# Another slot for one stage of the first tile, and another order of the last steps

### Which function is being tuned?

```python
h = tokens(x)                                  # 64 x 92 x 128, a linear map of 16x32 patches, stride 8
h = h + attention(layernorm(h))                # 8 heads of 16, softmax over 92 keys
xn = layernorm(h)
q = (xn @ W_q).reshape(b, n, 2, 8, 64)         # two halves of keys, 8 heads
sim = einsum('pbnhd,hkpd->pbnhk', q, keys)     # 64 scores for each half and head
sx, ix = top_k(sim[0], 16)
sy, iy = top_k(sim[1], 16)
all_scores = sx[..., :, None] + sy[..., None, :]       # 16 x 16
scores, pk_idx = top_k(all_scores, 16)
w_down, w_up = down_embed[pk_idx], up_embed[pk_idx]
g = softmax(scores) * gelu(einsum('bnd,bnhkd->bnhk', xn, w_down))
out = h + einsum('bnhk,bnhkd->bnd', g, w_up)
```

### What does the change do?

In the plan of VectorE's blocks the second stage of tile 0 may begin at the earliest three units after the end of its first stage, where it was two; the rule of the other tiles stays. At the end TensorE's warming matmuls are 9, not 12; both halves of `last_heads` come ahead of the transposition of tile 44; tile 45's output matmul comes ahead of tile 44's. `last_weights` multiplies in one operation for each head (eight in all) where it used two operations for each half. VectorE copies the output of tile 45, SyncE stores it, and the store of tile 44 is issued by ScalarE.

```diff
--- before.py
+++ after.py
@@ -94,7 +94,7 @@
         credit = min(credit + (EARLY_RATE if j < EARLY_SLOTS else rate), 8.0)
         while len(BLOCKS) < len(todo) and credit >= 1:
             what, t, i = todo[len(BLOCKS)]
-            if what == "first" and j < done[t] or what == "second" and j < ended[t] + 2:
+            if what == "first" and j < done[t] or what == "second" and j < ended[t] + (3 if t == 0 else 2):
                 credit = 0.0
                 break
             BLOCKS.append((what, t, i))
@@ -303,7 +303,6 @@
         wsum4 = sb("wsum4", [128, TS, 4, NC])
         wsum2 = sb("wsum2", [128, TS, 2, NC])
         wsum1 = sb("wsum1", [128, TS, NC])
-        lsel = sb("lsel", [128, HEADS, NC])
         lnorm = sb("lnorm", [128, HEADS, NC])
         gel = sb("gel", [128, GSLOTS, NC])
         gelT = sb("gelT", [128, 3, 128])
@@ -374,6 +373,7 @@
         gelT_ps, gelT_ready, last_ps, last_norm = sem("gelT_ps"), sem("gelT_ready"), sem("last_ps"), sem("last_norm")
         u_ready, pair_u, last_u = sem("u_ready"), sem("pair_u"), sem("last_u")
         pair_ps = sem("pair_ps")
+        last_out_ps, last_out, stored_last = sem("last_out_ps"), sem("last_out"), sem("stored_last")
         uT_ps, uT_ready = sem("uT_ps"), sem("uT_ready")
         out_ps, out_ready = sem("out_ps"), sem("out_ready")
         stored = [sem(f"stored{i}") for i in range(2)]
@@ -389,10 +389,6 @@
 
         def gslots(k):
             return slice(LATE[k][0] % GSLOTS, LATE[k][-1] % GSLOTS + 1)
-
-        def out_slot(k):
-
-            return 2 if k == len(LATE) - 1 else 0
 
         def xslot(t):
             return XS * (SET_OF[t] % XSETS) + t - SETS[SET_OF[t]][0]
@@ -414,7 +410,7 @@
                 tiles = LATE[k]
                 sp.wait_ge(out_ready, k + 1)
                 rows = out_rows[128 * tiles[0]:128 * (tiles[-1] + 1), :].rearrange("(t p) d -> p t d", p=128)
-                sp.dma_start(rows, out_sb[k % 2][:, out_slot(k):out_slot(k) + len(tiles), :]).then_inc(stored[k % 2], 16)
+                sp.dma_start(rows, out_sb[k % 2][:, 0:len(tiles), :]).then_inc(stored[k % 2], 16)
 
             def place_q(g):
                 n = NB
@@ -445,10 +441,12 @@
                     store(k)
                 if pos % 8 == 1 and DVE_FRONT <= pos // 8 + 1 < GROUPS:
                     place_q(pos // 8 + 1)
-            for k in range(PAIR, len(LATE)):
-                store(k)
+            store(PAIR)
+            sp.wait_ge(last_out, 1)
+            sp.dma_start(out_rows[128 * (NT - 1):128 * NT, :], out_sb[PAIR % 2][:, 2, :]).then_inc(stored_last, 16)
             for i in range(2):
-                sp.wait_ge(stored[i], 16 * len(range(i, len(LATE), 2)))
+                sp.wait_ge(stored[i], 16 * len(range(i, PAIR + 1, 2)))
+            sp.wait_ge(stored_last, 32)
 
         @block.tensor
         def _(pe):
@@ -654,22 +652,22 @@
 
             def last_outs():
 
-                for i in range(12):
+                for i in range(9):
                     pe.wait_ge(top_done, 8 * (NT - 2) + i + 1)
                     keep_warm(FB, 256)
                 pair_heads()
                 last_heads(0)
+                last_heads(1)
                 pe.wait_ge(u_ready, PAIR + 1)
                 tr(FB[:, 0:128], u[:, (NT - 2) % NS, :], ident[:]).then_inc(uT_ps, 1)
-                last_heads(1)
                 pe.wait_ge(pair_u, 1)
                 for i, bank_of in enumerate((CT, S2)):
                     last = mm(bank_of[:, 0:DM], uT[0:NC, i, :], w_up[0:NC, :], start=False, stop=True)
                 last.then_inc(out_ps, 1)
+                pe.wait_ge(last_u, 1)
+                mm(S0[:, 0:DM], uT[0:NC, 3, :], w_up[0:NC, :], start=False, stop=True).then_inc(last_out_ps, 1)
                 pe.wait_ge(uT_ready, PAIR + 1)
                 mm(S1[:, 0:DM], uT[:, 2, :], w_up[:], start=False, stop=True).then_inc(out_ps, 1)
-                pe.wait_ge(last_u, 1)
-                mm(S0[:, 0:DM], uT[0:NC, 3, :], w_up[0:NC, :], start=False, stop=True).then_inc(out_ps, 1)
 
             def fold_keys(part):
 
@@ -881,13 +879,11 @@
             def late_out(k):
                 n = len(LATE[k])
                 act.wait_ge(out_ps, k + 1)
-                if k < len(LATE) - 1:
-                    wait(act, stored[k % 2], 16 * (k // 2))
-                banks = {PAIR: (CT, S2), PAIR + 1: (S1,), PAIR + 2: (S0,)}.get(k, (W1,))
+                wait(act, stored[k % 2], 16 * (k // 2))
+                banks = {PAIR: (CT, S2), PAIR + 1: (S1,)}.get(k, (W1,))
                 w = n // len(banks)
                 for i, bank_of in enumerate(banks):
-                    at = out_slot(k) + i * w
-                    last = run(out_sb[k % 2][:, at:at + w, :], bank_of[:, 0:w * DM].rearrange("p (t d) -> p t d", d=DM),
+                    last = run(out_sb[k % 2][:, i * w:(i + 1) * w, :], bank_of[:, 0:w * DM].rearrange("p (t d) -> p t d", d=DM),
                                ACT.Copy)
                 last.then_inc(out_ready, 1)
 
@@ -940,8 +936,10 @@
             exp_top(len(LATE) - 1)
             act.wait_ge(uT_ps, PAIR + 1)
             run(uT[:, 2, :], FB[:, 0:128], ACT.Copy).then_inc(uT_ready, 1)
-            for k in range(PAIR, len(LATE)):
-                late_out(k)
+            late_out(PAIR)
+            late_out(PAIR + 1)
+            act.wait_ge(out_ready, PAIR + 2)
+            act.dma_start(out_rows[128 * (NT - 2):128 * (NT - 1), :], out_sb[(PAIR + 1) % 2][:, 0, :]).then_inc(stored_last, 16)
 
         @block.vector
         def _(dve):
@@ -1026,13 +1024,14 @@
                 dve.tensor_scalar(rscaled[:, at, :], rden[:, at, :], 1.0 / TAKEN, None, ALU.mult).then_inc(last_chain, 1)
 
             def last_weights(t, half):
-                tt, at, h = nc.vector.tensor_tensor, t % NS, slice(4 * half, 4 * half + 4)
+                at = t % NS
                 dve.wait_ge(top_done, 8 * t + 7 + half)
                 dve.wait_ge(cand_exp, t + 1)
-                tt(lsel[:, h], expc[:, at, h], left[:, at, h], ALU.mult).then_inc(last_chain, 1)
-                dve.wait_ge(last_chain, 4 + half)
-                tt(lnorm[:, h], lsel[:, h], rscaled[:, at, h].unsqueeze(2).to_broadcast([128, 4, NC]),
-                   ALU.mult).then_inc(last_norm, 1)
+                dve.wait_ge(last_chain, 3)
+                for h in range(4 * half, 4 * half + 4):
+                    last = dve.scalar_tensor_tensor(lnorm[:, h, :], left[:, at, h, :], rscaled[:, at, h:h + 1],
+                                                    expc[:, at, h, :], ALU.mult, ALU.mult)
+                last.then_inc(last_norm, 1)
 
             def pair_product():
                 dve.wait_ge(pair_ps, 1)
@@ -1044,6 +1043,9 @@
             def last_product():
                 dve.wait_ge(last_ps, 2)
                 nc.vector.tensor_tensor(uT[0:NC, 3, :], W0[0:NC, 0:128], gelT[0:NC, 2, :], ALU.mult).then_inc(last_u, 1)
+                dve.wait_ge(last_out_ps, 1)
+                dve.wait_ge(stored[PAIR % 2], 16 * (PAIR // 2))
+                dve.tensor_copy(out_sb[PAIR % 2][:, 2, :], S0[:, 0:DM]).then_inc(last_out, 1)
 
             def early_hT(g):
                 dve.wait_ge(tok_ps, g + 1)
```

### Where does the old version spend its time?

How to read it: one execution, slowest core, us unless ns; L and a number is a source line. 1 busy time by engine, 2 the same in 40 slices (tenths; PEclk the granted TensorE clock), 3 DMA queues, 4 the chain that set the end, 5 groups by cost and what they waited for, 6 DMA issues and landing times.

```text
span 645.3 us, 17770 instructions
## 1 busy us (share of the span) xinstructions
PE 550.3 (85%) x3854; PEld 474.3 (73%) x3854; DVE 599.6 (93%) x5376; ACT 387.5 (60%) x1279; POOL 415.9 (64%) x989
## 2 busy tenths in 40 slices
PE   8998998889899998887887998888979979784448
PEld 6987887778778887876776877777878868752237
DVE  4546599999999999999999999999999999999996
ACT  3356675966577766765685577566656767653201
POOL 2013444669767858677776667696785697668465
PEclk9999898999979998999999899889997999686769
DMA  6001000000101010100010101000000000000001
GB/s 152 2 22 33 5 23 18 17 24 17 32 16 32 19 31 21 29 21 20 5 30 19 32 20 30 20 19 19 19 27 20 20 8 21 2 14 1 14 1 30
DMA packets 23399, 14.59 MB, mean 23 GB/s; under 512 B 12682, under 2 KB 22972, under 8 KB 23228
## 3 DMA queue, kind: packets, MB, share of 16 engines
q1 hardware_dynamic: 23148, 13.19, 8.1%
q10 hardware_dynamic: 144, 0.26, 0.2%
HBM read 7.59 MB, written 3.01 MB: 16 GB/s over the span
## 4 chain that ended last, share of the span: by engine, by line
DVE 77%; PE 13%; issue 6%; ACT 2%; POOL 2%; DVEq 0%; POOLq 0%; ACTq 0%
DVE sims L964 19%; DVE best L962 14%; DVE best L967 13%; DVE left L989 9%; DVE left L984 8%; DVE top L987 5%; DVE top L982 4%; DVE negm L996 3%; PE ps L607 3%; PE ps L513 2%; PE ps L464 1%; PE ps L536 1%; PE ps L602 1%; PE ps L521 1%; POOL rstd L1178 1%
## 5 line engine op out<-in xcount | busy, mean ns | idle before, releaser
L964 DVE MATCH_REPLACE8 sims<-best,sims 128x64 f32<-128x64 f32 x736 | 143.5, 207 | 0.0
L810 ACT ACTIVATE probs<-ps,negm 128x92 f32<-128x92 f32 x384 | 100.8, 339 | 49.9 <-DVE negm L996 49.5
L1209 POOL TENSOR_TENSOR cand<-less 128x32 f32<-128x32 f32 (+5 forms) x506 | 124.4, 286 | 9.5 <-POOL less L1196 6.4
L513 PEld LDWEIGHTS ps<-kT,qm 128*128 128x128 f32 x768 | 103.7, 196 | 32.9 <-issue 32.1
L602 PE MATMUL ps<-w_sim,xn2T 128*128 128x512 f32 x184 | 107.8, 671 | 1.8 <-ACT xn2T L849 1.1
L513 PE MATMUL ps<-kT,qm 128*128 128x92 f32 x768 | 106.7, 276 | 0.6 <-issue 0.6
L536 PEld LDWEIGHTS ps<-vx,probsT 92*92 92x92 f32 x1024 | 101.8, 168 | 0.1
L536 PE MATMUL ps<-vx,probsT 92*92 92x17 f32 x1024 | 100.2, 231 | 0.0
L962 DVE MAX8 best<-sims 128x8 f32<-128x64 f32 x736 | 98.1, 207 | 0.4 <-ACT sims L863 0.4
L967 DVE MAX8 best<-sims 128x8 f32<-128x64 f32 x736 | 97.9, 207 | 0.0
L1176 POOL TENSOR_SCALAR var<-ss 128x1 f32<-128x1 f32 (+2 forms) x64 | 12.2, 191 | 120.5 <-ACT junk L775 78.2
(11 more groups left out here) (137 smaller groups left out, 1146.1 us busy)
## 6 DMA issues: line engine op xcount, KB each, us to landing
xT<-x_dram SPq DMA_DIRECT2D x32, 186.0 KB, 2.7
qm<-q_all SPq DMA_DIRECT2D x240, 11.5 KB, 1.8
out_dram<-out_sb SPq DMA_DIRECT2D x14, 192.0 KB, 2.1
sims<-qkpack_dram SPq DMA_DIRECT2D x1, 768.0 KB
w_tok<-wpack_dram ACTq DMA_DIRECT2D x1, 256.0 KB, 3.5
w_att<-wpack_dram SPq DMA_DIRECT2D x1, 256.0 KB, 5.3
out_dram<-out_sb SPq DMA_DIRECT2D x1, 128.0 KB, 1.8
out_dram<-out_sb SPq DMA_DIRECT2D x2, 64.0 KB, 1.7
```

The source lines that it names most:

```text
L513: last = mm(S[j % 3][:, i * NP:(i + 1) * NP], qm[g % 2][:, b, half, i * 128:(i + 1) * 128], kT[g % 2][:, b * NP:(b + 1) * NP], start=True, ...
L810: last = run(probs[j % 2][:, i, :], S[j % 3][:, i * NP:(i + 1) * NP], ACT.Exp, bias=negm[:, j % 8, i:i + 1])
L964: last = dve.match_replace(out=src, in_to_replace=best[:, at, p, h, 0:8], in_values=src, imm_value=TAKEN)
L1209: last = tt(dst, sx, sy, ALU.add)
```

### What were the times without the change?

| | before |
|---|---|
| median of 3 runs | 647.11 us |
| profiled execution, its time | 647.08 us |
| its span in the profile | 645.3 us |
| VectorE (DVE) busy | 599.6 us, 93% |
| TensorE (PE) busy | 550.3 us, 85% |
| GpSimd (POOL) busy | 415.9 us, 64% |
| ScalarE (ACT) busy | 387.5 us, 60% |

### What happened to the run time?

The edit saved 0.64% of the run time.

| | before | after |
|---|---|---|
| median | 647.61 us (17 runs, 645.41 to 649.97) | 643.20 us (17 runs, 640.63 to 645.81) |
| ratio | | 0.9936, 95% interval 0.9918 to 0.9954 |
| profiled execution, its time / its span | 647.08 / 645.3 us | 642.98 / 639.4 us |

By the ratio the kernel is 4.1 us faster (0.64% of 647.61); the interval goes from 3.0 to 5.3 us. The times of the two profiled executions differ by 4.1 us as well, but their spans, from the first to the last instruction, by 5.9 us. The profiled execution of the kernel after spent 642.98 - 639.4 = 3.6 us outside its span, where the sixteen others of that kernel spent 2.1 to 2.3 us and the profiled one before 1.8 us.

What follows compares the result with a forecast made beforehand. VectorE, busy 93% of the span, was taken to bound the kernel, with TensorE the chain at the end; 4 us from the start-up and 0.8 us from the end made 4.8 us, so 642.3 us, range 640.2 to 645.0.

Steps and rivals of the forecast that it cites:

- The normalisation comes at about 58.8 us and TensorE goes on almost without a gap: Start-up, tile 0's second stage: normalisation after its first two blocks, not at 61.58 us; TensorE's 2.35 us wait goes, 2.3 us gained.
- Without the gap the slow stretch behind it goes too: TensorE, 62 to 69 us: eight projection matmuls taking 2.66 us against 1.45 later should speed up; estimated 2 us more.
- The first stage of tile 1 starts later: Start-up: TensorE sets the pace there; in the slower case, 3 to 4 us later holds up row maxima and TensorE, 648.5 us.
- What is gained before 80 us reaches the end: VectorE, whole span: busy 93% with hardly any idle time after about 80 us, so earlier gains should reach the end.
- Three warming matmuls less let `pair_heads` start 0.75 us earlier, and all behind it stays: Last 12 us, TensorE as the chain: nine warming matmuls, pair_heads about 0.75 us earlier, its 3.69 us unchanged; end sum 0.8 us.
- The last weights are off the path: Last 12 us, VectorE: the last weights in eight small operations are off the path.
- VectorE's copy and the store issued by ScalarE are worth some tenths: Last 12 us, behind TensorE's chain: this copy and store gain some tenths of a us, within the end's 0.8 us.
- the start-up: Around 52 to 80 us: shorter TensorE wait plus the slow stretch gone, 2.3 to 4.8 us, likeliest 4.

### Why was the prediction right, and where it was not?

The change gained 4.1 us (647.61 to 643.20 us, ratio 0.9936, interval 0.9918 to 0.9954); 642.3 us was forecast, a gain of 4.8.

**The main cause is the earlier normalisation of the third pair's attention output (ctx_tok).** TensorE's order is fixed. Before, it stood 2.35 us at its transposition of ctx_tok, since VectorE wrote ctx_tok only at 61.58 us, behind the second stage of tile 0, which had itself waited 4.82 us for GpSimd. After, ctx_tok comes at 58.52 us and TensorE does not wait. With that normalisation alone moved forward in the old kernel, the time was 643.73 us (ratio 0.9935); with it alone moved back in the new kernel, 648.01 us (0.9987). The new slot of the stage alone gave 641.91 us (0.9926), the new end alone 647.19 us (0.9990). These times leave nothing that could be measured for the rest of the change.

The steps are judged on the stretch from VectorE's row maxima of unit 13 to those of unit 19, which took 26.81 us in the trace before and 20.93 us in the one after. Step by step:

- *The normalisation comes at about 58.8 us and TensorE goes on almost without a gap, worth 2.3 us.* The first half is right: it came at 58.52 us. The wait by itself is worth some 1.8 us in this stretch. With the gap filled by dummy matmuls, so that TensorE still comes no sooner but keeps its clock, the stretch takes 23.51 us, and 21.73 us with the normalisation moved forward in the same old slot. The new slot takes a further 0.8 us off the stretch (20.93 us); a likely reason, not tested alone, is that the row maxima of unit 14 no longer stand behind the stage (they come 3.38 us after those of unit 13, and 7.73 us with the normalisation moved forward).
- *Without the gap the slow stretch behind it goes too, 2 us more.* The mechanism is right in the traces: granted clock 0.72 from 58 to 70 us before, 1.00 after, and 1.00 with the gap merely filled. The size is not one number. It is 3.3 us in the trace of before (26.81 against 23.51 us), but 1.7 us in the traces of two other kernels with the same wait (25.19 us with the new end alone, 25.17 us with the normalisation moved back). The Trainium skill, "TensorE: Matmul & The Clock Gate", section "Part 1: The HAM clock gate", says that the default state is throttled and that activity releases it, and that the point at which a burst of matmuls gets the faster clock differs by 0.5 us either way from run to run. The traces agree with the first, by the clock that fell behind a wait of 2.35 us and rose again while TensorE was busy; the differences here are larger than that 0.5 us, as the lower level lasted 3.4 us in two traces and 6.8 us in the third. Over the runs, filling the gap gained nothing that can be measured (1.0004, at most 1.4 us by the interval). So 2 us lies within what the traces show and is on the high side for the runs.
- *The first stage of tile 1 starts later (in the way to a slower kernel that the prediction names, by 3 to 4 us and at a cost).* Wrong. It began at 63.36 us, against 63.70 before: with TensorE at full clock the row maxima in front of it, those of unit 16, were there by 63.00 us.
- *What is gained before 80 us reaches the end.* Nearly. The lead was 6.3 us at the row maxima of unit 19 (79.58 to 73.28 us; 0.4 of it stood already at 52 us and is no effect of the change) and 5.6 us at tile 45 (631.57 to 625.99 us). The 0.7 us went in one wait of VectorE for TensorE's scores at 113.92 us, 2.37 us long, where the kernel before had waited 1.05 and 0.44 us. TensorE had just been slow again: its granted clock was 0.66 from 110 to 115 us, where the kernel before had 1.00 and had been slow earlier, at 0.83 from 100 to 110 us.
- *Three warming matmuls less let `pair_heads` start 0.75 us earlier, and all behind it stays: 0.8 us.* This step failed. The start did move: from VectorE's first top MAX8 of tile 45 it was 3.76 us before and 2.94 us after. But what is behind it did not stay. TensorE came to the second half of `last_heads` before VectorE and stood 0.52 us, and from the start of `pair_heads` to the end of TensorE's work it took 7.78 us where it had taken 7.30. From that MAX8 to the end of the span it was 13.7 us before and 13.4 us after. With the slot alone, whose end is the old one, it was 13.1 us: there TensorE had entered its warming matmuls 2.30 us ahead of that MAX8, not 1.52, and the surplus three cost nothing. Even the 0.3 us is no gain in time, since the kernels with the new end spend 0.3 us more outside the span (median 2.15 against 1.86 us), and the end alone took as long as the kernel before (0.9990).
- *The last weights are off the path.* Wrong, as the 0.52 us shows. They were off it only while TensorE was late. The form of them hardly matters: with the two-operation form put back the wait was 0.44 us.
- *VectorE's copy and the store issued by ScalarE are worth some tenths.* Nothing was seen of it. From the end of the last copy to the end of the span it is 645.3 - 642.95 = 2.35 us before and 639.4 - 637.02 = 2.38 us after.

So the mechanism of the larger part was right, and that the total lies as near as it does is partly luck: its terms missed in opposite directions. In the traces the start-up gave 5.9 us and not 4, and the end 0.3 us and not 0.8; 0.7 us was given back in between, 0.4 us was chance before the stretch began, and that makes the 5.9 us between the two spans. The two times differ by only 4.1 us, since the profiled execution after spent 1.8 us more outside its span than the one before. The median span of the seventeen executions after is 641.1 us, 1.7 us more than the traced one, and where that lies was not traced. A single trace can mislead here: TensorE goes slow a second time between 95 and 115 us, for 3.4 to 13.7 us, and in two traces the 1.6 us gained up to unit 19 were lost again there. How often each length comes over many runs was not measured, and so it stays open why filling the gap did not shorten the time though it shortened its trace.

### What carries over to other kernels?

When engines follow fixed orders, look at what stands behind a wait in the same queue: here a 0.42 us operation behind a 4.82 us wait for other data cost 4 us, and moving that one operation gave as much as re-planning the stage. A gap on TensorE can have two prices, its length and the slower clock behind it; the second changes from run to run, so read it from several traces and check it against times before it goes into a sum. Near the end, before counting a gain on the engine that is last, look how much slack the others have behind it: VectorE had too little, and an expected 0.8 us became 0.3. And compare the times with the spans: those 0.3 us were in the span alone, and 1.8 of the 5.9 us between the two spans were not in the times.

### What did the runs show of the hardware?

The same wait does not cost the same. TensorE stood 2.34 or 2.35 us in front of the same transposition in three traces. The granted clock in steps of 2 us (1.00 is 2.4 GHz, 0.50 is 1.2 GHz; between them both levels fall in the step) was, from 62 us on:

| step | kernel before | end alone | normalisation moved back |
|---|---|---|---|
| 62 to 64 us | 0.59 | 0.73 | 0.95 |
| 64 to 66 us | 0.50 | 0.50 | 0.50 |
| 66 to 68 us | 0.50 | 0.92 | 0.70 |
| 68 to 70 us | 0.71 | 1.00 | 1.00 |

With TensorE busy all the while, the lower level lasted about twice as long in the first as in the two others. The share of a step spent at it is twice what the clock lacks to 1.00, so in steps of 2 us it lasted (0.41 + 0.50 + 0.50 + 0.29) x 4 = 6.8 us against (0.27 + 0.50 + 0.08) x 4 = 3.4 us and (0.05 + 0.50 + 0.30) x 4 = 3.4 us. Half of each is what it takes away: 3.4 and 1.7 us, which is what the stretches lost (3.3 and 1.7 us).

A second slow stretch comes some 35 to 50 us later, in all eight traces, with and without the first. In six of the seven kernels below the clock fell behind a wait of TensorE of 1.88 to 2.38 us for ScalarE's ctxT (2.38 us before, ended at 101.61 us). In the kernel after a wait of 2.03 us at the same place, ended at 95.32 us, left the clock at 1.00; it fell only at about 111 us, after 4 us in which TensorE was busy for 2.48. So not every gap of 2 us takes the clock down. The granted clock in steps of 5 us, how long the lower level lasted by it (ten times the sum of what is lacking to 1.00), and the distance between the row maxima of unit 13 and those of unit 33:

| kernel | 95 to 100 us | 100 to 105 us | 105 to 110 us | 110 to 115 us | lower level | unit 13 to 33 |
|---|---|---|---|---|---|---|
| before | 1.00 | 0.83 | 0.83 | 1.00 | 3.4 us | 87.00 us |
| end alone | 1.00 | 0.55 | 0.50 | 0.93 | 10.2 us | 86.95 us |
| normalisation moved back | 1.00 | 0.63 | 0.50 | 0.50 | 13.7 us | 88.60 us |
| gap filled | 1.00 | 0.66 | 1.00 | 1.00 | 3.4 us | 83.69 us |
| normalisation moved forward | 1.00 | 0.66 | 1.00 | 1.00 | 3.4 us | 81.92 us |
| slot alone | 0.66 | 0.65 | 1.00 | 1.00 | 6.9 us | 81.47 us |
| after | 1.00 | 1.00 | 1.00 | 0.66 | 3.4 us | 81.90 us |

The two kernels that were 1.6 us ahead of the kernel before at unit 19, thanks to their shorter first slow stretch, are level with it (86.95 us) and 1.6 us behind it (88.60 us) at unit 33. So a lead read at 80 us says little of the time as long as the second stretch is not looked at too.

Times of one kernel spread by 5 us and more between executions (640.63 to 645.81 us after, 643.63 to 650.33 us before in the second set), so differences under 1 us could be read only inside the traces. That the slow stretches make this spread is likely by the table, but was not shown.

The same multiplication of 128x200 elements on VectorE took 1.02 us in the first half of the last weights and 0.37 us in the second, in the kernel before and again in the run with the old last weights. In the first half GpSimd ran a 0.86 us multiplication at the same time; in the second a 0.46 us one overlapped as well, so overlap alone does not explain it. It was not looked into.
